# Gate rows spread over the partitions by DMA instead of TensorE in two mixture-of-experts stages

**Trace summary.** The page is one execution under the profiler, slowest core; times in us unless marked ns, Lnnn a source line. Parts: engine busy times, 40 slices in busy tenths (PEclk is TensorE's granted clock), DMA queues, the critical chain, the costliest instruction groups (busy, mean ns, idle before and its releaser), DMA issues. The chain is left out here.

```text
span 2753.2 us, 36691 instructions
## 1 busy us (share of the span) xinstructions
PE 2494.4 (91%) x14204; PEld 985.1 (36%) x14204; DVE 1735.8 (63%) x3011; ACT 1286.6 (47%) x1505; POOL 911.1 (33%) x746
## 2 busy tenths in 40 slices
PE   7489999999999599997868899999999998689998
PEld 3233333333333343332645433333333332243332
DVE  6655454544444346666656688998888881068886
ACT  1323333333434355553335676666666666533332
POOL 5247777777777400000248820000000000200000
PEclk9689999999999789999877999999999999969999
DMA  2000000000000100000000000000000000010000
GB/s 68 18 1 1 1 1 1 1 1 1 1 1 1 30 1 1 1 0 11 1 10 1 1 1 1 1 1 1 1 1 1 1 1 1 1 32 9 8 5 12
DMA packets 12083, 16.10 MB, mean 6 GB/s; under 512 B 5414, under 2 KB 9451, under 8 KB 11603
## 3 DMA queue, kind: packets, MB, share of 16 engines
q1 hardware_dynamic: 11910, 13.76, 1.8%
HBM read 11.35 MB, written 2.20 MB: 5 GB/s over the span
## 5 line engine op out<-in xcount | busy, mean ns | idle before, releaser
L1207 DVE TENSOR_REDUCE at_mx<-at_max_ps 128x1 f32<-128x512 f32 (+3 forms) x1152 | 669.4, 638 | 141.1 <-PE at_max_ps L1059 88.8
L1136 ACT ACTIVATE at_probs<-at_exp_ps 128x1024 f32<-128x1024 f32 (+3 forms) x576 | 523.9, 951 | 266.2 <-PE at_exp_ps L1081 205.7
L664 POOL TENSOR_TENSOR at_total<-at_total,at_probs 128x1024 f32<-128x1024 f32 x224 | 528.7, 2360 | 123.9 <-ACT at_probs L616 106.4
L711 DVE CUSTOM_DVE_ANT_0 at_with_bias<-at_max_ps,at_spread 128x1024 bf16<-128x1024 f32 x256 | 313.2, 1223 | 332.5 <-PE at_max_ps L533 332.5
L616 ACT ACTIVATE at_probs<-at_exp_ps 128x1024 f32<-128x1024 f32 x256 | 262.4, 1025 | 395.4 <-PE at_exp_ps L562 388.5
L1059 PE MATMUL at_max_ps<-at_KT,at_QT 96*128 96x512 bf16 (+3 forms) x1152 | 368.8, 369 | 4.5 <-DVE at_mx L1207 3.8
L1081 PE MATMUL at_exp_ps<-at_QT,at_KT 99*128 99x512 bf16 (+3 forms) x1152 | 332.8, 366 | 7.7 <-ACT at_probs L1136 5.0
L1471 PE MATMUL moe_up<-XT,moe_w 64*128 64x512 f32 x1280 | 334.8, 639 | 0.5 <-ACT moe_hidden L1552 0.4
L1614 DVE TENSOR_TENSOR moe_hidden<-moe_hidden,moe_gate_ps 128x1024 f32<-128x1024 f32 (+1 forms) x152 | 253.2, 1666 | 114.6 <-ACT moe_hidden L1552 103.2
L1096 PE MATMUL at_o_ps<-at_probs,at_V 128*32 128x512 f32 (+3 forms) x2304 | 288.6, 573 | 11.8 <-ACT at_probs L1136 11.6
L1179 POOL TENSOR_TENSOR at_heads<-at_heads,at_rec 128x1024 f32<-128x1024 f32 x16 | 30.4, 1902 | 742.3 <-DVE at_rec L1225 742.2
(11 more groups left out here) (290 smaller groups left out, 2732.1 us busy)
## 6 DMA issues: line engine op xcount, KB each, us to landing
inv_rows<-x_rows_dram SPq DMA_DIRECT2D x8, 264.0 KB, 7.5
inv_chan<-x_chan_dram SPq DMA_DIRECT2D x4, 512.0 KB, 6.7
out_dram<-U SPq DMA_DIRECT2D x16, 128.0 KB, 1.8
moe_w<-moe_w_dram SPq DMA_DIRECT2D x3, 576.0 KB
moe_w<-moe_w_dram SPq DMA_DIRECT2D x2, 704.0 KB
at_QT<-at_nm_turned SPq DMA_DIRECT2D x48, 4.0 KB, 1.7
at_k_exp_rows<-at_k_exp_rows_dram SPq DMA_DIRECT2D x1, 396.0 KB
at_q_rows<-at_bias_part SPq DMA_DIRECT2D x12, 32.0 KB
```

Source lines behind the costliest of these rows:

```text
L664: pool.tensor_tensor(block_sum, block_sum, probs[:, n % PROBS, :, :], ALU.add).then_inc(total_step, 1)
L711: dve.tensor_tensor_reduce(with_bias[:, :], max_ps[:, :, :].rearrange("p a q -> p (a q)"), spread[:, start:start + 1024], 1.0, LOWEST, ALU ...
L1136: act.activation(probs[:, units % PROBS, :, c0:QB], exp_ps[slot % 2][:, :, c0:QB], ACT.Exp, scale=HD ** -0.5).then_inc(slot_done, 1)
L1207: dve.tensor_reduce(mx[:, n % 2, h * SUB + s, c:c + 1], max_ps[maxes % MAX_BUFS][:, 0:keys], AX.X, ALU.max).then_inc(max_read, 1)
```

**Timings so far.**

| what | before |
|---|---|
| time, median of 3 runs | 2748.76 us (2743.76 to 2749.02) |
| the profiled execution | 2754.88 us, its span 2753.2 us |
| TensorE busy | 2494.4 us, 91% of the span |
| VectorE busy | 1735.8 us, 63% |
| up, L1471, 1280 instructions | 334.8 us busy, mean 639 ns |
| gate spread, L1495, 304 instructions | 372 to 606 ns each, median 376 |
| down, L1513, 928 instructions | 236.4 us busy, mean 614 ns |
| gate multiply on VectorE, L1614, 152 | 253.2 us busy, mean 1666 ns (1214 ns with 1024 elements) |
| unit product of the last stage on VectorE, L1607, 88 | 107.4 us busy, mean 1221 ns |
| DMA, whole program | 16.10 MB, mean 6 GB/s |

**Computes.**

```python
# third part: one shared expert and 8 routed ones, hidden size 256
shared = gelu(x @ W1s + b1s) @ W2s + b2s
rw = softmax(x @ Wr); topw, topi = top_k(rw, 2); topw = topw / topw.sum(-1, keepdims=True)
mask = sum(one_hot(topi, 8) * topw[..., None], axis=-2)
h = gelu(einsum('bsd,edf->bsef', x, W1p) + b1p)
priv = einsum('bsef,efd->bsed', h, W2p) + b2p
h_out = x0 + shared + einsum('bsed,bse->bsd', priv, mask)
...
# fifth part: 8 routed experts, hidden size 170, gated units
weights = top-2 of softmax(flat @ router_w.T), normalised
for e in range(8):
    hh = silu(flat @ w1[e].T) * (flat @ w3[e].T)
    out = out + weights[:, e:e + 1] * (hh @ w2[e].T)
```

**Modification.** The gates of a block stay fp32. They are transposed once, copied to SBUF (`gate_t`) and written to a scratch tensor in device memory, 8 rows of 4 KB. The SyncE queue then reads for each step the row of each expert back into the 128 partitions of one of 4 (first stage) or 5 (last stage) buffers `gate_wide`, 512 KB a step, and VectorE multiplies by that buffer. The spread on TensorE, the 0/1 matrices and the splitting into bf16 parts are gone. The hidden units of the last stage are laid out anew: eight units hold the first 128 rows of one expert each, and three hold 48 rows of each expert (42 real ones and 6 zero rows), so that such a unit is loaded in 3 or 4 pieces. "turn" of later blocks comes one step earlier in the first stage and two in the last. The biases of the first stage's output are multiplied in fp32.

```diff
-GATE_PARTS, BIAS_PARTS = (0, 0, 0, 1, 1, 2), (0, 1, 2, 0, 1, 0)
...
-def moe_steps(per_block, shared):
+def moe_steps(per_block, shared, early):
...
-        nb, k = divmod(b - 2 - shared, per_block)
-        if k == 0 and 0 <= nb < blocks:
+        nb, k = divmod(b - 3 + early, per_block)
+        if k == 0 and 0 < nb < blocks:
             steps.append(("turn", nb, 0))
+        elif b == 2 + shared:
+            steps.append(("turn", 0, 0))
...
+REST = 48
+
+
+def hidden_slots(size):
+
+    if size % P == 0:
+        return [(e, j) for e in range(NE) for j in range(size)]
+    slots = [(e, j) for e in range(NE) for j in range(P)]
+    slots += [(e, P + j) for e in range(NE) for j in range(REST)]
+    return slots
+
+
+def gate_pieces(k, size, gated):
+
+    if not gated:
+        return [(0, P, k)]
+    owner = [e for e, _ in hidden_slots(size)[k * P:(k + 1) * P]]
+    edges = [p for p in range(P) if p == 0 or owner[p] != owner[p - 1]] + [P]
+    return [(lo, hi, owner[lo]) for lo, hi in zip(edges, edges[1:])]
...
-    parts = (0, 1, 2) if gated else GATE_PARTS
-    GR = len(parts) * E
-    GK = C
-    steps = moe_steps(PER, shared)
...
+    EARLY, GB = (3, 5) if gated else (1, 4)
+    steps = moe_steps(PER, shared, EARLY)
+    pieces = [gate_pieces(k, size, gated) for k in range(PER - shared)]
+    loads_to = [0] * (NB * (PER - shared))
+    for m in range(NB * (PER - shared)):
+        loads_to[m] = (loads_to[m - GB] if m >= GB else 0) + len(pieces[m % (PER - shared)])
...
-                eng.wait_ge(cols_zero, 2)
-                step_done(eng.tensor_tensor(whole[:, :, 0:NE], p, oh, ALU.mult))
-                step_done(eng.tensor_copy(part[0], whole))
-                step_done(eng.tensor_tensor(rest, whole, part[0], ALU.subtract))
+                eng.wait_ge(cols_zero, 1 + shared)
+                if nb >= 2:
+                    eng.wait_ge(turned, nb - 1)
+                eng.tensor_tensor(whole, p, oh, ALU.mult).then_inc(cols_ready, 1)
                 yield
-                step_done(eng.tensor_copy(part[1], rest))
-                step_done(eng.tensor_tensor(rest, rest, part[1], ALU.subtract))
-                step_done(eng.tensor_copy(part[2], rest))
-                yield
-                first = 0
-                for i in range(3):
-                    times = parts.count(i)
-                    eng.tensor_copy(gate_cols[:, rows, first * E:(first + times) * E].rearrange("p t (r e) -> p t r e", e=E),
-                                    part[i].unsqueeze(2).broadcast_to([P, SUB * B, times, E])).then_inc(cols_ready if nb else first_cols, 1)
-                    first += times
-                yield
+
+        def weigh(eng, n):
+
+            m = gates_to(n)
+            eng.wait_ge(hid_ready, TPU * (n + 1))
+            eng.wait_ge(wide_in[(m - 1) % GB], 16 * loads_to[m - 1])
+            tile = hid[:, n % HB, :, :, :]
+            eng.tensor_tensor(tile, tile, gate_wide[:, (m - 1) % GB, :, :].unsqueeze(1).broadcast_to([P, TPU, B, QB]),
+                              ALU.mult).then_inc(weighted, 1)
+
...
+                for nb in range(NB):
+                    sp.wait_ge(gate_in, nb + 1)
+                    for a in range(B):
+                        sp.dma_start(scratch[nb * NE:(nb + 1) * NE, a * QB:(a + 1) * QB],
+                                     gate_t[a * C:a * C + NE, nb % 2, :]).then_inc(gate_out, 16)
+                    sp.wait_ge(gate_out, 16 * B * (nb + 1))
+                    for k, ranges in enumerate(pieces):
+                        m = nb * len(pieces) + k
+                        if m >= GB:
+                            sp.wait_ge(weighted, m - GB + 1)
+                        for lo, hi, e in ranges:
+                            sp.dma_start(gate_wide[lo:hi, m % GB, :, :].rearrange("p b q -> p (b q)"),
+                                         scratch[nb * NE + e:nb * NE + e + 1, :].broadcast_to([hi - lo, B * QB])
+                                         ).then_inc(wide_in[m % GB], 16)
+                    if out is not None and nb:
+                        store(nb - 1)
...
                     elif step == "turn":
+                        pe.wait_ge(cols_ready, n + 1)
                         if n:
-                            pe.wait_ge(cols_ready, 3 * n)
                             pe.wait_ge(gate_in, n)
                         else:
-                            pe.wait_ge(cols_zero, 2)
-                            pe.wait_ge(first_cols, 3)
+                            pe.wait_ge(cols_zero, 1 + shared)
                             pe.wait_ge(logits_in, 2 * B)
                         if fins:
                             pe.wait_ge(fin_read, fins)
                         for s in range(SUB):
-                            j = n * SUB + s
-                            mm = pe.transpose(turned_ps[:, s * P:(s + 1) * P],
-                                              gate_cols[:, B * j:B * (j + 1), :].rearrange("p b r -> p (b r)"), identb[:, :])
+                            mm = pe.transpose(fin_ps[:, s * P:(s + 1) * P],
+                                              gate[:, n % 2, B * s:B * (s + 1), :].rearrange("p b r -> p (b r)"), ident[:, :])
                         mm.then_inc(turned, 1)
                         turns += 1
-                    elif step == "gate":
-                        m = gates_to(n)
-                        pe.wait_ge(gate_in, nb + 1)
-                        if m > 1:
-                            pe.wait_ge(weighted, m - 1)
-                        for a in range(B):
-                            mm = pe.matmul(gate_ps[:, a, :], pick[half(a, GK), k - shared, :], gate_t[half(a, GK), cols],
-                                           start=True, stop=True)
-                        mm.then_inc(gate_mm, 1)
                     elif step == "down":
                         if k == 0 and nb:
                             pe.wait_ge(o_copied, nb)
                         if k == 0 and not gated:
                             pe.wait_ge(gate_in, nb + 1)
-                            pe.wait_ge(b2_in, 16 * 2 * len(BIAS_PARTS))
                             for a in range(B):
-                                pe.matmul(o_ps[half(a), :], b2_rows[half(a, GR), :], gate_t[half(a, GR), cols],
+                                pe.matmul(o_ps[half(a), :], b2[half(a, E), :], gate_t[half(a, E), nb % 2, :],
                                           start=True, stop=False)
                         if k < shared:
                             pe.wait_ge(hid_ready, 2 * (n + 1))
...
                     elif step == "turn":
                         act.wait_ge(turned, n + 1)
-                        act.activation(gate_t[:, n * QB:(n + 1) * QB], turned_ps[:, 0:QB], ACT.Copy).then_inc(gate_in, 1)
+                        if n >= 2:
+                            act.wait_ge(gate_out, 16 * B * (n - 1))
+                            act.wait_ge(down_mm, (n - 2) * PER + 1)
+                        act.activation(gate_t[:, n % 2, :], fin_ps[:, :], ACT.Copy).then_inc(gate_in, 1)
...
-                if not gated:
-                    dve.wait_ge(w_in, 16 * weights.loads)
-                    for i in range(3):
-                        dve.tensor_copy(b2_part[i][:, :], b2[:, i % 2, :]).then_inc(b2_step, 1)
-                        dve.wait_ge(b2_step, 2 * i + 1)
-                        if i < 2:
-                            dve.tensor_tensor(b2[:, (i + 1) % 2, :], b2[:, i % 2, :], b2_part[i][:, :],
-                                              ALU.subtract).then_inc(b2_step, 1)
-                            dve.wait_ge(b2_step, 2 * i + 2)
-
...
-                PIECES = 9
+                PIECES = 7
...
                     elif step == "gate":
-                        m = gates_to(n)
-                        dve.wait_ge(hid_ready, TPU * (n + 1))
-                        dve.wait_ge(gate_mm, m)
-                        tile = hid[:, n % HB, :, :, :]
-                        dve.tensor_tensor(tile, tile, gate_ps[:, :, :].unsqueeze(1).broadcast_to([P, TPU, B, QB]),
-                                          ALU.mult).then_inc(weighted, 1)
-                        done, slots = k - shared, PER - 1
-                        if nb + 1 < NB:
+                        weigh(dve, n)
+                        done, slots = k - shared, PER - shared - EARLY
+                        if nb + 1 < NB and done < slots:
                             for _ in range(PIECES * done // slots, PIECES * (done + 1) // slots):
                                 next(gates)
                     elif step == "fin":
...
+def in_slots(w):
+
+    slots = hidden_slots(F1)
+    out = np.zeros((1, len(slots), C), np.float32)
+    for place, (e, j) in enumerate(slots):
+        if j < F1:
+            out[0, place] = w[e, j]
+    return out
...
+        t[name + "gates"] = nc.dram_tensor(name + "gates_scratch", (NQ * NE, B * QB), F32, kind="Internal").ap()
```

(97 more changed lines are left out.)

**Forecast.** TensorE was taken to bound both expert stages. Spread -47, shorter gating tail -6, fp32 +10, round trip +3 and VectorE stalls +7 sum to -33 us, thus 2715 us, range 2698 to 2738.

**After the run.** New time over old: 0.9895, so faster.

The changed kernel takes 2720.01 us (median of 5 runs, 2714.74 to 2729.44) against 2749.02 us of the kernel before beside it: the ratio is 0.9895, 95% interval 0.988 to 0.991. In a second comparison, beside the experiments, it takes 2711.69 us (2707.61 to 2717.52) against 2748.96 us: ratio 0.9865, 0.9844 to 0.9887. It gains 29 and 37 us. The profiled execution is the shortest of the first comparison, 2714.74 us, and the profiled execution of the kernel before, 2754.88 us, is longer than its five timed runs there (2743.76 to 2751.23 us). So this pair of profiles differs by 40 us, more than the medians do.

The account below looks back on a forecast made before the run.

Parts of the forecast that it names:

- the largest term: Both expert stages: taking the gate spread off TensorE saves 152 x 0.31 = 47 us, all on the path.
- The costs of going to fp32: On TensorE: fp32 transposes cost 0.5 us more, 16 times, 8 us; fp32 bias matmuls cost 2 us.
- The waits for the gates: First-stage transposes waited 0.63 us per block for VectorE's gating tail; shortening it gives back about 4 us.
- VectorE in the last stage: VectorE becomes some 90% busy, about full in a block's eight gating steps; stalls cost 7 us over 7 blocks.
- the round trip through device memory: First block of each stage: it now waits for this trip, about 3 us lost in all.
- a shorter gating chain at the two starts: Starts of both stages: the shorter gating tail on VectorE gives back some 2 us.
- The transfers: Gate loads of 512 KB per 2.83 us step take 1.6 to 2.4 us each, hidden by four or five buffers.
- The strongest way to a slower kernel: Gate loads at 150 GB/s, 3.5 us each, pace the last stage: 32 us longer, kernel 2764 us; chance of slower 0.12.

**Why the prediction was right, and where its sum was not.**

The changed kernel took 2720.01 us where 2715 was forecast, and 2711.69 us in a second comparison; both lie in the range of 2698 to 2738 us. The direction and the reason were right, but the largest term was half as large again as what was measured (47 us for 32). With 32 us in its place the forecast's own sum gives a gain of 18 us. What made up for it was not forecast: the ends of the stages, the granted clock, and stretches outside the two stages. That the sum came so close is in part luck.

**The main cause.** TensorE bounds both expert stages, and the change takes from it 152 pairs of small bf16 products that spread the gates, 0.21 us each, 32 us in all. The step of a stage shows the price: 4.00 us before and 3.79 us after in the first stage, 3.14 and 2.93 us in the last, and 4.00 and 3.14 us again with the products put back. Two runs show it from both sides in the whole time. With these products put back alone in the changed kernel, it took 2746.2 us against 2711.7 us, 34.5 us more; by the profiles 26.1 us of that lie in the two stages after their starts, and 8.9 us in a stretch that no edit touches. With the spread done only once per stage in the old kernel it took 2717.2 us against 2749.0 us, 31.7 us less; there the waits for the only gate buffer are gone too.

**The term that was mis-sized.** The prediction priced a spread at 0.31 us, the distance from its start to the start of the next product, and so counted 47 us. The step became 0.21 us shorter, in both stages. The other 0.10 us is the difference between the old distance from the up products to the spread (1.82 us) and the new one from the up products straight to down (1.92 us). It could have been read before the run: in the first stage every block has one step without a spread, and there down starts 1.06 us after the second half of up (1142.70 to 1143.76), where a spread starts after 0.96 us (2560.01 to 2560.97). The Trainium skill, page "TensorE: Matmul & The Clock Gate", section "Wait — 56ns, not 53.3ns?", gives 215.7 ns from start to start for a product of 512 columns at the full clock, and the page "TensorEngine Tiling (Array Packing)", section "Key Properties", says that different tiles of the array can work in parallel. The trace agrees with both: the step became 0.21 us shorter without the pair of 64-row products, the time of one.

**The costs of going to fp32.** Forecast were 8 us for the transposes and 2 us for the bias products. The transposes hold TensorE 0.58 us instead of 0.32, and 16 of them make 4 us. The bias products take 1.00 us instead of 0.34, and 8 of them make 5.3 us. The sum of 9.3 us lies close to the 10 us forecast because two errors offset each other.

**The waits for the gates.** Forecast was a gain of 4 us in the first stage, since the gating tail is shorter. TensorE's waits at the transposes there fell from 4.4 us to none. But they were gone as well when the spread alone was taken out of the old kernel, with its long gating tail kept, and they stayed gone when the products were put back behind the shorter tail. So either part alone brings this gain, and the shorter tail is not needed for it. In the last stage, whose steps leave VectorE less room, they rose from 4.8 to 7.1 us.

**The ends of the stages.** The prediction had no term for them. In the last steps of a stage TensorE has no up products left, and before the change each spread waited there until VectorE was done with the only gate buffer. The last four steps of the first stage took 11.3 us and take 6.9 us, those of the last stage 8.9 and 6.1 us. Three spreads at 0.21 us in each are 1.3 us of that; the other 5.9 us are this wait in the main. With the products put back, but without a wait for a buffer, the four steps of the first stage took 8.3 us. In the last stage part of it is the clock, granted at 0.83 around these steps before the change (2736 to 2746 us) and at 1.00 after it (2695 to 2705 us).

**VectorE in the last stage.** The prediction allowed 7 us of stalls, 1 us a block. Of the 18.1 us that 86 spreads are worth in the main part, putting them back cost only 12.1 us; so about 6 us were lost again once the steps were shorter. Half of it stands in the waits of the transposes for VectorE, 7.1 us without the spread and 4.2 with it; for the rest there are steps of 2.99 to 3.15 us among those of 2.93, in which a down product waits for the gate multiply (2.99 and 3.02 us) or an up product for VectorE to free its buffer (3.15 us). TensorE is no longer the only limit there: VectorE is busy 60 of 70 us.

**The start of the stages.** About 3 us were set aside for the round trip through device memory in the first block. In the first stage TensorE waited 2.5 us for the first weighted rows, where it had waited 2.4 us for VectorE before. In the last stage it waited 0.9 us for them, where there was no such wait before, and 0.6 us more than before at up products. By these waits the round trip cost some 1.5 us at most. Against it stood 2 us for a shorter gating chain at the two starts. The starts up to the first down product became 2.5 and 2.0 us shorter in the profiles of the first comparison, but that is not shown to be the chain: with the spread alone taken out and the long chain kept, the first start was 24.6 us, where it was 27.8 us before and 25.3 us in the changed kernel. The granted clock goes with these lengths (0.60 at 27.8 us, 0.68 at 24.6 and 25.3 us; in the last stage 0.57 at 29.0 us, 0.66 at 27.0 us and 0.79 at 23.7 us).

**The transfers.** The strongest way to a slower kernel was that the loads run at 150 GB/s and set the pace. They moved 174 GB/s in the last stage with the DMA engines 55% busy, which by an estimate from these two numbers is 174 / 0.55 = 316 GB/s at full use, or 1.7 us for the 524 KB of a step of 2.93 us; the prediction had 1.6 to 2.4 us. Pieces of 48 partitions landed in 3.2 us, whole ones in 4.1. With all loads but the first four or five of each stage removed the kernel took 2715.9 us against 2711.7: nothing was gained. The Trainium skill, page "DMA: Bandwidth & Descriptors", section "Why a DMA increments its semaphore by 16 and not by 1", says that a transfer uses the largest number of engines up to 16 that divides the slowest dimension of both its sides; that is a reason for ranges in multiples of 16 partitions. No run here loads another range, so neither the rule nor the benefit of 48 rows over the 42 real ones is shown.

**The sum, stage by stage.** The price of 0.21 us can be checked against the whole, from the first down product of a stage to the last. In the first stage that stretch fell by 17.4 us. 63 spreads are 13.2, the waits at the transposes 4.4, the waits around the spread and down 5.0 before and 2.5 after; back go 4.6 us of bias products and 1.8 of transposes, 7 each. That sums to 13.7 us. Of the remaining 3.7 us some 1.7 belong to the clock: from 995 to 1015 us it was granted at 0.89 and 0.94 in the old kernel and at 1.00 in the new one. Another 1.2 us lie in the last four steps, beyond their spreads and recorded waits, and 0.8 us are not explained. In the last stage it fell by 14.7 us: 86 spreads are 18.1 and the last four steps 2.1 beyond their spreads; back go 2.3 us of waits at the transposes, 1.8 of transposes and 1.8 in the other steps that last longer. That sums to 14.3 us.

**What to carry to other kernels.**

The price of a small product between two others on TensorE is the length of the step with it less that without it, and not the distance to its successor: look in the old trace for a place where the two neighbours meet directly. A product that writes a single buffer also ties TensorE to the reader of that buffer, which shows where TensorE has little else to do: look at the last steps of a stage by themselves. Broadcasting a row over the partitions by DMA relieved TensorE here, with queues that were idle before, loads issued some steps ahead, and an estimated 1.7 us at full rate for a step of 2.93 us. VectorE beside it, 86% busy, kept a third of the gain in the last stage (6 of 18 us): ask of each neighbour how much room it has.

**What the runs showed of the hardware that was not expected.**

Two bf16 products of 64 rows by 512 columns cost 0.21 us as a pair, but an fp32 down product right behind an fp32 up product starts 0.10 us later than such a bf16 pair would. The fp32 transposes start as late behind the second half of up (1126.35 to 1127.41, 1.06 us), and the fp32 bias product does behind up (1134.70 to 1136.62, 1.92 us). So in these traces the 0.10 us comes with each change from the 64-row products of 128 columns to products of another shape, and it would then lie between spread and down in the old kernel, as part of the 0.31 us. No run isolates it.

Nine waits of VectorE for a load, 84.5 us in total and up to 11.9 us each, cost next to nothing: eight of them stand before the first gate multiply of each block of the first stage, and without the seven of them that follow the first block the main part was just as long (284.6 us). In that pause down works through multiplied rows kept in buffers.

The stretch between the stages, which no edit touches, varied from 1126.4 to 1135.3 us over six profiles, and two profiles of the same changed kernel differ by 5.5 us there and by 3.3 us in the start of the last stage. The granted clock goes with it. First profile of the changed kernel, two windows of that stretch and the start of the last stage:
```profile
1422.90:1472.90 50.00, 38.91 (x293) 25.70 (x293) 30.82 (x74) 24.52 (x31) 43.29 (x104) 0.73 0.01 2
1472.90:1572.90 100.00, 87.87 (x639) 44.48 (x640) 65.36 (x122) 62.84 (x77) 86.26 (x194) 0.93 0.01 1
2404.80:2431.80 27.00, 25.38 (x160) 15.39 (x160) 12.12 (x30) 10.87 (x15) 0.00 (x0) 0.66 0.18 51
```
and the second, at the same distances:
```profile
1424.50:1474.50 50.00, 38.65 (x299) 25.64 (x300) 31.71 (x76) 24.76 (x31) 43.34 (x104) 0.76 0.01 2
1474.50:1574.50 100.00, 88.10 (x689) 45.38 (x687) 69.56 (x131) 67.07 (x81) 91.83 (x208) 0.98 0.01 1
2400.90:2424.60 23.70, 21.49 (x158) 11.76 (x158) 12.05 (x30) 11.14 (x15) 0.00 (x0) 0.79 0.19 58
```
The clock was at its full level for a larger share in the second (0.98 against 0.93 in the middle window, 0.79 against 0.66 in the last), with the same kernel. Both shares are means over stretches that TensorE ran partly at 1.2 and partly at 2.4 GHz. These two profiles differ by 8.8 us in the two stretches (5.5 and 3.3), and the longer ones have the lower clock; that the clock is the cause of all of it was not tested. Whether it is all of the difference between the two comparisons (2720.0 and 2711.7 us) stays open.
